# Ninety more constant products a pass on TensorE, ahead of its waits

### What is the reference?

```python
h = _L0_tok_ref(x, ...)                      # token table
h = h + _L0_attn_ref(_layernorm(h), ...)     # graph attention over shared edges
h = h + _L0_ffn_ref(_layernorm(h), ...)      # 64 experts, top 6 ("lattice")
h = h + _L1_attn_ref(_layernorm(h), ...)     # 16 query heads, window of 128, rotated keys
h = h + _L1_ffn_ref(_layernorm(h), ...)      # 32 experts
h = h + _L2_attn_ref(_layernorm(h), ...)     # compressed queries and keys, causal
h = h + _L2_ffn_ref(_layernorm(h), ...)      # 8 experts of 256, top 1, with a capacity
h = h + _L3_attn_ref(_layernorm(h), ...)     # plain attention
h = h + _L3_ffn_ref(_layernorm(h), ...)      # causal attention, then 8 experts of 170, top 2
return h
```

### What was edited?

`attention` gets two parameters, `rest` and `busy`, and has PE compute `busy[0]` and `busy[1]` constant products ahead of its first two waits for probabilities. Other calls are new or have a larger count. All of it is in PE's instruction stream; no other engine's program changes. In one pass it adds 90 products (180 matmul records).

```diff
-            def attention(first, count, operands, ordinal, q, k, v, heads, full, mask, dv):
+            def attention(first, count, operands, ordinal, q, k, v, heads, full, mask, dv, rest=1, busy=(0, 0)):
...
                 for u in range(2 * count):
                     s, c = u // 2, u % 2
+                    if u < 2:
+                        hold(rest, busy[u])
                     pe.wait_ge(at_probs, due(at_probs, nth(first + s, c)))
...
             def banded(count):
...
+                hold(0, 3)
                 for c in CH:
                     pe.wait_ge(qT_ready, due(qT_ready, nth(1, c)))
                     scores(0, c)
                 for u in range(2 * count):
                     s, c = u // 2, u % 2
+                    if u == 0:
+                        hold(3, 4)
                     if s + 1 < count:
                         pe.wait_ge(at_probs, due(at_probs, nth(s, c)))
...
-                hold(3, 14)
+                hold(3, 16)
...
-                hold(3, 18)
+                hold(3, 21)
...
-                features("L1_attn_in", xn)
+                features("L1_attn_in", xn, busy=22)
...
                     if c == 0:
                         hold(3, 12 if t else 3)
+                    elif t == 1:
+                        hold(0, 10)
                     pe.wait_ge(q_roped, due(q_roped, nth(t, c)))
...
-                features("L1_ffn_in", xn, rest=3, busy=7)
+                features("L1_ffn_in", xn, rest=3, busy=10)
...
-                features("L2_attn_in", xn, busy=7)
+                features("L2_attn_in", xn, busy=9)
...
-                          1, False, causal, D)
+                          1, False, causal, D, busy=(3, 4))
...
-                hold(0, 4)
+                hold(0, 7)
                 for c in CH:
                     pe.wait_ge(f2_hot, due(f2_hot, c + 1))
...
+                hold(0, 2)
                 for c in CH:
                     pe.wait_ge(f2_mask, due(f2_mask, c + 1))
...
+                hold(3, 4)
                 for c in CH:
                     pe.wait_ge(f2_xm, due(f2_xm, c + 1))
...
-                features("L3_attn_in", xn, rest=3, busy=34)
+                features("L3_attn_in", xn, rest=3, busy=37)
...
-                          1, True, None, D)
+                          1, True, None, D, busy=(5, 0))
...
+                hold(0, 4)
                 for c in CH:
                     pe.wait_ge(qk_rows, due(qk_rows, nth(2, c)))
...
-                          lambda s, c, e, kt_: kk[c][:, kt_, 96 + 16 * s:112 + 16 * s], 2, False, causal, 16)
+                          lambda s, c, e, kt_: kk[c][:, kt_, 96 + 16 * s:112 + 16 * s], 2, False, causal, 16,
+                          rest=2, busy=(5, 0))
...
-                features("L3_moe_in", xc, busy=6)
+                features("L3_moe_in", xc, busy=10)
...
+                            if part == 0 and t == 0 and c == 0:
+                                hold(2, 4)
                             if part == 0:
                                 pe.wait_ge(f4_h, due(f4_h, nth(15, c)))
```

### What does the profiler show before the change?

The page is one execution under the profiler, slowest core; times in us unless marked ns, Lnnn a source line. Parts: engine busy times, 40 slices in busy tenths (PEclk is TensorE's granted clock), DMA queues, the critical chain, the costliest instruction groups (busy, mean ns, idle before and its releaser), DMA issues.

```text
span 1379.4 us, 21849 instructions
## 1 busy us (share of the span) xinstructions
PE 1227.5 (89%) x8327; PEld 929.5 (67%) x8327; DVE 803.8 (58%) x2992; ACT 552.5 (40%) x1499; POOL 162.4 (12%) x159
## 2 busy tenths in 40 slices
PE   6899799898999789898899979989899978998898
PEld 5587456668688556667778745666768855676777
DVE  6765894443737687335457589543473658833535
ACT  6524393214424277201442439321433326811144
POOL 1000510000000240001000051000000015000100
PEclk9989899897899889979899989979879889998889
DMA  7000000000000000000000000000000000000000
GB/s 189 1 1 1 0 2 1 1 0 1 1 5 1 1 1 1 1 0 1 1 5 1 2 1 1 1 1 0 1 0 5 1 1 1 1 1 0 1 0 5
DMA packets 3652, 8.41 MB, mean 6 GB/s; under 512 B 2706, under 2 KB 3027, under 8 KB 3228
## 3 DMA queue, kind: packets, MB, share of 16 engines
q1 hardware_dynamic: 3548, 7.02, 1.9%
HBM read 6.50 MB, written 0.52 MB: 5 GB/s over the span
## 4 chain that ended last, share of the span: by engine, by line
PE 66%; DVE 24%; ACT 5%; issue 2%; POOL 2%; DMA 1%; SPq 0%; POOLq 0%; DVEq 0%
PE ps L397 51%; PE ps L401 15%; DVE sm L1664 2%; POOL rstd L357 2%; ACT pr L916 1%; DVE qT L1668 1%; DVE att L1668 1%; ACT pr L942 1%; DVE att L1457 1%; DVE kk L1476 1%; DVE sm L1458 1%; DVE parts L1216 1%; ACT pT L877 1%; DVE mx L1352 1%; DVE sm L1459 1%
## 5 line engine op out<-in xcount | busy, mean ns | idle before, releaser
L357 POOL TENSOR_TENSOR rstd<-st,half 128x2 f32<-128x2 f32 x96 | 68.9, 734 | 1095.5 <-DVE st L1223 946.9
L397 PE MATMUL ps<-pack_early 128*128 128x128 f32 x1280 | 186.2, 313 | 0.3
L397 PEld LDWEIGHTS ps<-pack_early 128*128 128x128 f32 x1280 | 179.6, 227 | 5.2 <-issue 3.6
L397 PE MATMUL ps<-pack_late,xT 128*128 128x340 f32 (+6 forms) x608 | 168.7, 429 | 9.2 <-DVE sm L1459 3.5
L896 ACT ACTIVATE xT<-ps 64x256 f32<-64x256 f32 (+1 forms) x80 | 29.1, 377 | 340.3 <-PE ps L401 339.8
L397 PEld LDWEIGHTS ps<-pack_late,xT 128*128 128x128 f32 (+1 forms) x608 | 106.0, 211 | 67.3 <-issue 22.1
L916 ACT ACTIVATE pr<-ps,nb,exs 128x128 f32<-128x128 f32 (+1 forms) x256 | 127.5, 517 | 11.8 <-DVE nb L1316 11.7
L401 PE MATMUL ps<-pack_early,pr 128*128 128x128 f32 x536 | 86.3, 295 | 22.8 <-ACT pr L942 15.2
L1432 DVE TENSOR_TENSOR zb<-xn,prob 128x512 f32<-128x512 f32 x128 | 81.5, 687 | 33.6 <-PE ps L401 33.2
L970 ACT ACTIVATE zT<-ps 128x512 f32<-128x512 f32 x128 | 70.4, 595 | 65.5 <-PE ps L401 65.5
L401 PEld LDWEIGHTS ps<-pack_early,pr 128*128 128x128 f32 x536 | 60.7, 148 | 52.1 <-ACT pr L942 20.6
(11 more groups left out here) (285 smaller groups left out, 2166.6 us busy)
## 6 DMA issues: line engine op xcount, KB each, us to landing
pack_late<-in_late SPq DMA_DIRECT2D x1, 2752.0 KB
pack_late<-in_late SPq DMA_DIRECT2D x1, 1116.5 KB
pack_early<-in_early SPq DMA_DIRECT2D x1, 704.5 KB, 5.4
pack_early<-in_early SPq DMA_DIRECT2D x1, 544.0 KB
att<-in_ids SPq DMA_DIRECT2D x1, 512.0 KB
tower_out<-pack_early SPq DMA_DIRECT2D x4, 128.0 KB, 2.0
vecs<-in_vecs SPq DMA_DIRECT2D x1, 224.0 KB
pack_late<-in_late SPq DMA_DIRECT2D x1, 186.9 KB
```

What stands on the lines that cost most here:

```text
L357: nc.gpsimd.tensor_tensor(rstd[c][:, 0:2], st[c][:, 2, 0:2], half[:, 0:1].to_broadcast([P, 2]), ALU.pow).then_inc(rstd_ready, 1)
L397: return nc.tensor.matmul(o, l, r, start=start, stop=stop, **k)
```

### What were the times without the change?

| what | before |
|---|---|
| time, median of 3 runs | 1385.04 us |
| profiled execution: time, span | 1381.18 us, 1379.4 us |
| mean granted TensorE clock | 0.905 of full |
| busy: PE, PEld | 1227.5 us (89%), 929.5 us (67%) |
| busy: DVE, ACT, POOL | 803.8 us (58%), 552.5 us (40%), 162.4 us (12%) |
| chain that ended last | PE 66%, DVE 24%, ACT 5%, issue 2%, POOL 2%, DMA 1% |

### Faster or slower?

Run time went down by 3.0%.

The changed kernel takes 1344.68 us (median of 4 runs, 1340.53 to 1347.18) against 1386.28 us for the kernel before (median of 4, 1382.87 to 1390.1). The ratio is 0.970, with a 95% interval of 0.9671 to 0.9729: it is 3.0% faster, 41.6 us. The profiled execution of the kernel before (1381.18 us) was faster than every timed one, and that of the changed kernel (1346.93 us) was among its slower ones, so the traces account for 34.3 us of it (spans of 1379.4 and 1345.1 us).

A forecast was written before the change was run, and what follows sets the result against it. TensorE was taken to bound most of a pass, at a mean clock of 0.905. Winning 10 us a pass less 3 to 4 us of overrun gave net 6, 25 us in four: 1360 us, range 1337 to 1386 us.

The forecast's parts named there:

- the most that could be won: Half-clock work on the chain: 33 us a pass at most, much of it running into VectorE or hiding under other products.
- the ninety products fit the gaps at full clock only: TensorE's waits in a pass: ninety products take 21.8 us at full clock, 0.46 us each at half, against 32.4 us idle.
- the win of 10 us a pass: L2 experts 4 us; windowed attention, plain attention and last block 2 to 3 us each, from less half-clock work.
- net 6: Whole pass: 10 us won less about 3 to 4 us of overrun leaves 6 us a pass, 25 us in four.
- 2 to 3 each: Around the windowed attention, the plain attention and the last block: 2 to 3 us a pass won at each.
- instead of 4: L2 experts: 4 us a pass won; their first eight matmuls took 3.78 us behind a gap, 1.99 us later.
- The 3 to 4 us a pass for products that outlast their waits: Added products running past their waits, above all where the clock still falls: about 3 to 4 us a pass lost.
- The way to the other side: Thin products pull the clock down; ninety products, 41 us a pass, overrun 32 us idle: 1405 us; chance of slower 0.11.

### Why the kernel got faster, and how far the prediction was right

The main cause is TensorE's clock: the kernel got 3.0% faster (1386.28 to 1344.68 us) because the added products kept the clock at 2.4 GHz through waits where it had fallen to 1.2 GHz. The time at half clock (twice what the mean granted clock lacks of 1.00, times the span) went from 262 to 105 us. With the same added products made 8 columns wide instead of 128, TensorE was recorded as busy (95% of the span against 93% in the changed kernel), the half-clock time was 301 us and the kernel took 1410.12 us; so neither the filled queue nor the busy record pays, but the clock.

The prediction gave 1360 us, 25 us of gain; 41.6 us were measured, inside the range of 1337 to 1386 us.

The prediction took what the mean clock of 0.905 lacks, 33 us a pass or 131 us in all, as the most that could be won, and said that much of it would not reach the end. Both held. The traces give back 157 us of half clock, worth 0.5 each at most, and 34.3 us of time, 0.22 us each. The other kernels with wide products agree, by the spans of their profiled executions: with only the products up to the windowed attention added (1375.9 us, 226 us of half clock), with only the later ones (1356.2 us, 168) or with the counts ahead of the L2 attention and the last router put back (1355.9 us, 152), each us of half clock more than the changed kernel's cost 0.25, 0.18 and 0.23 us.

Where the rest went can be read from the traces, by laying their clock records over TensorE's matmul records. Of the half-clock time of the kernel before, 169 us lay on its own work, 65 us on constant products and 29 us on idle time; after, 56, 48 and 2 us. So 113 of the 157 us were on work that counts, and that work got 57.7 us shorter (52 us if overlapping records are counted once), some 0.5 us for each; the other 44 us lay on constant products and on idle time. Then the constant products took 81.4 us more, and idle time fell by only 58.0 us: 57.7 - (81.4 - 58.0) = 34.3 us. The Trainium skill, in the page TensorE: Matmul & The Clock Gate, section Terms, puts the penalty at the throttled time times the share of pulses withheld, which is 0.5 here; the trace agrees for the half clock on the kernel's own work (57.7 us for 113 us), and for the time of the whole kernel the measured 0.22 decides.

That the ninety products fit the gaps at full clock only was right: 44 records filled 5.18 of the 5.84 us ahead of the L1 attention at full clock, and 44 records of 8 columns, which let the clock fall, took 7.77 us there and outlasted the wait. The same page, section "HAM oscillation — how this bites in real kernels", tells that a wait throttles the array again and the next burst starts cold; the trace before agrees, with a clock of 0.50 behind the 5.84 us (796 to 798 us, third pass).

The step that was mis-sized is the win of 10 us a pass, of which net 6 was to remain. Shortened stages gave 51.2 us in four passes, 12.8 a pass, and lengthened ones took 16.9, 4.2 a pass, against 3 to 4 forecast; net 8.6 a pass in the traces, and 10.4 by the medians. By stage, the windowed attention with the stage ahead of it gave 2.7 us a pass, the plain attention 3.0 and the last block's causal attention and hidden layer 2.5, as forecast (2 to 3 each). The L2 experts gave 2.6 us instead of 4: the forecast read them in the third pass, and there the clock fell, while it did not in the first and the last. The L2 attention, 1.4 us a pass, and the first block, 0.6, were not counted; that they make up for the L2 experts is luck. The first eight products of the L2 experts in the first and the second pass of the kernel before, with the same idle time ahead of them (timeline: start us, us, engine line op out<-in xcount, idle before and its releaser):

```profile
272.60 1.99 PE L397 MATMUL ps<-pT,pack_late 128*128 128x256 f32 x8 [1.01 <-DVE pT L1555]
```

```profile
599.10 3.78 PE L397 MATMUL ps<-pT,pack_late 128*128 128x256 f32 x8 [1.02 <-DVE pT L1555]
```

The 3 to 4 us a pass for products that outlast their waits had the right size and, it seems, the wrong meaning. The time was lost where the clock still fell: 2.4 us a pass in the L1 experts and 1.4 us ahead of the last block's router. But taking out the six products a pass that outlasted their waits there made those two places 11 us shorter in four passes and the kernel 11 us slower (1355.96 us), with half clock back behind them; some 4 us of this lay in the first pass, where the instructions were still the same, and may be chance. And the fall in the L1 experts came with products elsewhere: with only the products up to the windowed attention added, and the L1 experts' own as before, they went from 66.7 to 71.4 us in four passes. Why the fall moved there is not shown.

The way to the other side, that thin work and not the gaps pulls the clock down, so that the products overrun, was true in part: in the L1 experts and in the last block's projections the clock falls while TensorE is recorded busy, and no added product there prevents it. It was wrong for the L1 attention and the plain attention, which have no half-clock time left in any pass.

### What carries over to other kernels?

Read the granted clock beside the busy row: here a gap of 5.84 us cost once itself and once more in the half-clock work behind it, and constant wide products in the gap were worth it where they ended with the wait at full clock. Count only the half clock that lies on work that counts, and take off what the fillers need beyond the idle time. Look at the same stage in every pass before sizing it, because the clock may fall in one and not in the next. Judge a filler by the whole kernel's time and not by its own row: without six products a pass that plainly outlasted their waits the kernel was 11 us slower, part of which may be chance.

### What did the runs show of the hardware that was not expected?

Being busy in the records did not hold the clock: with 44 matmul records of 8 columns back to back, TensorE busy for 2.00 of each 2 us, the clock fell to 0.50, and with 44 records of 128 columns at the same place it stayed at 1.00. Yet at full clock the two cost TensorE nearly the same, 2.30 and 2.40 us for 20 records.

The place of a fall is not set by its stage alone: the same instructions behind the same idle time of 1.0 us ran at full clock in the first pass (1.99 us) and at half clock in the second (3.78 us) of one execution. The Trainium skill's page TensorE: Matmul & The Clock Gate, section "What's actually happening", describes the monitor as free-running against the kernel, which would let a fall come and go with the moment a stage arrives; no run here tests that.
